# The pair form of the recurrence's right-hand side, made by ScalarE instead of VectorE

### Which function is being tuned?

```python
def step(state, inp):
    q_t, k_t, v_t, a_t, b_t = inp
    state = a_t[..., None, None] * state
    stored = jnp.einsum('bhij,bhj->bhi', state, k_t)
    delta = b_t[..., None] * (v_t - stored)
    state = state + jnp.einsum('bhi,bhj->bhij', delta, k_t)
    o_t = jnp.einsum('bhij,bhj->bhi', state, q_t)
    return (state, o_t)
_, outs = jax.lax.scan(step, state0, (qT, kT, vT, aT, bT))
...
h = _layernorm(x, axis=-1) * (1 + cb) + sb
```

### What was edited?

The pair form of the right-hand side leaves VectorE's list. ScalarE makes it at the end of its list of the step before, between the softmax's exponential and the second layer norm, by the helper `pair`, which stands in the kernel before: two copies, each scaled by a 0/1 column per partition (head_side). Per chunk these are four copies of 128 x 128 where VectorE had two products of 128 x 256.

```diff
--- before.py
+++ after.py
@@ -583,6 +583,12 @@
                             wait(act, "sc_done", e - 1)
                             act.activation(expl[:], logit[:], ACT.Exp, bias=nmax[:], accum_out=esum[:, 0:1]) \
                                 .then_inc(M["expl_done"], 1)
+                        later = r + 1
+                        if act_on(later):
+                            for h_ in range(2):
+                                wait(act, "rhsf_done", *half(later, h_))
+                                wait(act, "rturn_done", *half(later - 1, h_))
+                                pair(r_pair[:, units(h_)], rhs_f[:, units(h_)]).then_inc(M["rpair_done"], 1)
                         if act_on(o):
                             wait(act, "mean2_done", o)
                             wait(act, "xn2_done", o - 1)
@@ -766,13 +772,6 @@
                                 wait(v, "rpair_done", *half(r - 1, h_))
                                 v.tensor_tensor(out=rhs_f[:, units(h_)], in0=v4[:, kr, units(h_)], in1=banked(h_, KST),
                                                 op=ALU.subtract).then_inc(M["rhsf_done"], 1)
-                            for h_ in range(2):
-                                wait(v, "rhsf_done", *half(r, h_))
-                                wait(v, "rturn_done", *half(r - 1, h_))
-                                v.tensor_tensor(out=r_pair[:, units(h_)],
-                                                in0=bcast(rhs_f[:, units(h_)].unsqueeze(2), [P, HU, 2, C]),
-                                                in1=bcast(head_side[:].unsqueeze(1).unsqueeze(3), [P, HU, 2, C]),
-                                                op=ALU.mult).then_inc(M["rpair_done"], 1)
                             for h_ in range(2):
                                 wait(v, "rpair_done", *half(r, h_))
                                 wait(v, "rhs_done", *half(r - 1, h_))
```

### What did one profiled run look like?

How to read it: one execution, slowest core, us unless ns; L and a number is a source line. 1 busy time by engine, 2 the same in 40 slices (tenths; PEclk the granted TensorE clock), 3 DMA queues, 4 the chain that set the end, 5 groups by cost and what they waited for, 6 DMA issues and landing times. The chain is left out here.

```text
span 2840.8 us, 53178 instructions
## 1 busy us (share of the span) xinstructions
PE 2348.6 (83%) x18493; PEld 2239.3 (79%) x18493; DVE 2187.2 (77%) x5177; ACT 1284.4 (45%) x3372; POOL 1202.3 (42%) x1072
## 2 busy tenths in 40 slices
PE   3588888888888888888888888730399999999998
PEld 2488788787887888888888887720299999999998
DVE  2589999999999999999999999759745545555543
ACT  1344544545445454554544544220145445545553
POOL 2234444444444444444444444330144444444443
PEclk7799999999999999999999999865699999999999
DMA  1111121121112112112111211120023233233222
GB/s 51 27 28 39 37 46 38 37 46 39 37 38 42 40 37 46 37 36 47 37 38 37 43 40 35 33 91 30 19 46 71 42 75 75 44 70 75 46 44 29
DMA packets 346618, 125.58 MB, mean 44 GB/s; under 512 B 280929, under 2 KB 339761, under 8 KB 346225
## 3 DMA queue, kind: packets, MB, share of 16 engines
q1 hardware_dynamic: 321264, 88.48, 13.9%
q0 software_dynamic: 25088, 33.70, 7.3%
HBM read 54.69 MB, written 33.88 MB: 31 GB/s over the span
## 5 line engine op out<-in xcount | busy, mean ns | idle before, releaser
L1025 PEld LDWEIGHTS rec_banks<-ap,d_diag 128*128 128x128 f32 x2048 | 313.0, 245 | 174.8 <-issue 174.6
L1025 PE MATMUL rec_banks<-ap,d_diag 128*128 128x96 f32 x2048 | 321.2, 332 | 151.8 <-DVE d_diag L822 151.8
L1544 POOL DMA_INDIRECT out_dram<-ys,row_col x128 | 214.8, 1678 | 394.6 <-DVE ys L1313 375.0
L663 DVE TENSOR_TENSOR prod<-low,solved 128x2 f32<-128x2 f32 (+14 forms) x480 | 293.2, 611 | 5.8
L1425 PE MATMUL bank<-w_hi,act_lo 128*128 128x256 f32 x1024 | 288.3, 282 | 0.0
L1423 PE MATMUL bank<-w_hi,act_hi 128*128 128x256 f32 x1024 | 288.2, 281 | 0.0
L1424 PE MATMUL bank<-w_lo,act_hi 128*128 128x256 f32 x1024 | 288.1, 281 | 0.0
L1074 PE MATMUL gram<-mk,k_diag 128*128 128x96 f32 (+2 forms) x2048 | 251.9, 284 | 26.4 <-DMA k_diag<-k_pair 26.4
L1288 DVE TENSOR_TENSOR act_lo<-act_full,act_hi 128x512 fp32r<-128x512 f32 x256 | 174.9, 691 | 127.2 <-ACT act_hi L1386 127.0
L1074 PEld LDWEIGHTS gram<-mk,k_diag 128*128 128x128 f32 x2048 | 246.2, 200 | 29.0 <-DMA k_diag<-k_pair 29.0
L244 POOL TENSOR_TENSOR s_diag<-s_turn,pair_mask 128x1024 f32<-128x1024 f32 x64 | 178.0, 2782 | 146.7 <-DVE s_turn L842 146.7
(11 more groups left out here) (253 smaller groups left out, 6841.4 us busy)
## 6 DMA issues: line engine op xcount, KB each, us to landing
k_diag<-k_pair SPq DMA_DIRECT2D x256, 64.0 KB, 2.3
t_diag<-t_pair SPq DMA_DIRECT2D x128, 128.0 KB, 3.6
w_raw<-in_L_ffn_w_dram SPq DMA_DIRECT2D x16, 1024.0 KB
x<-in_L_attn_x_dram SPq DMA_DIRECT2D x64, 128.0 KB
xr<-in_L_attn_x_dram SPq DMA_DIRECT2D x64, 128.0 KB
out_dram<-x SPq DMA_DIRECT2D x64, 128.0 KB
h_rows<-h SPq DMA_DIRECT2D x64, 128.0 KB
tok<-h_rows,row_col POOLq DMA_INDIRECT x128, 2.8
```

What stands on the lines that cost most here:

```text
L663: v.tensor_tensor(out=pr, in0=bcast(a.unsqueeze(2), [P, 2, i, i]), in1=t, op=ALU.mult) \
L1025: ins = pe.matmul(twice(h_, j), d_diag[:, u].rearrange("p g i -> p (g i)"), repeated(moving), start=False, stop=True, skip_group_check=True)
L1544: pool.indirect_dma_start(out_rows, bass.IndirectOffsetOnAxis(ap=row_col[:, t, q:q + 1], axis=0), ys[:, q % RING, t, :], None, compute_op= ...
```

### What were the times without the change?

| | |
|---|---|
| time, median of 3 runs | 2849.72 us (2847.36 to 2850.61) |
| the profiled execution's own time | 2842.5 us |
| its span | 2840.8 us |
| busy over the span: PE, DVE, ACT, POOL | 83%, 77%, 45%, 42% |
| busy from 1000 to 1700 us (mixer): PE, DVE, ACT, POOL | 613.05, 655.28, 345.93, 325.07 us |
| r_pair on DVE | 128 operations, first at 143.9, last at 1846.7 us |

### What did the forecast say?

The prediction took VectorE to set the pace in the mixer's steps (busy 655.28 of 700 us). Handoff, 13 us more, against the side effect, 16 us less, summed to -3 us: 2847 us, range 2830 to 2866.

### Did it help?

Slower: a run takes 2.1% more time than it did.

| | before | after |
|---|---|---|
| time, median of 4 runs each | 2850.16 us | 2909.34 us |
| ratio, with 95% interval | | 1.0209 (1.0187 to 1.0230) |
| span of the profiled execution | 2840.8 us | 2910.2 us |

A forecast was written before the change was run, and what follows sets the result against it.

The forecast's parts named there:

- The handoff: Head of a mixer step, rhs_f to rhs: VectorE waits for ScalarE's copies, 0.2 us more a step, 13 us over 64.
- The side effect: At rhs: xn ends about 1.7 us later, GpSimd starts h after rhs; such a step gains up to 0.46 us.
- GpSimd's four operations will then meet later VectorE work: Later in the step: GpSimd meets other VectorE work, so the side effect counts as 0.25 us a step, 16 us gained.
- The delay itself goes no further: Later in the step: GpSimd and ScalarE both idle over a microsecond, so the delay was said to go no further.
- The way to the slow side: GpSimd's collision only moves to the solver's products, only handoffs count: about 2863 us; slower by over 0.2% had 0.37.

The follow-up runs named there:

- GpSimd let go early: The change, but GpSimd starts after the second layer norm's first small ScalarE step and scales x2 instead of xn2; 2852.73 us, ratio 1.0010.
- delay alone: Kernel before, VectorE's pair form kept; ScalarE makes the same four copies ahead of its second layer norm into an unread spare tile; 2915.04 us, ratio 1.0236.

### Why was the prediction wrong?

The prediction was 2847 us, in a range of 2830 to 2866; the kernel took 2909.34 us. The main cause is where GpSimd's work now falls. ScalarE's copies stand ahead of its second layer norm, GpSimd waits for that norm, and its products then start 1.7 us later in the step (in profiled steps 3.38 us behind the start of rhs_f, where it was 1.70), beside VectorE's short decay operations (16 columns each, ahead of d_diag, the operand that TensorE needs to update the state), which are held until GpSimd's operation ends. With the change left as it is and only GpSimd let go early, the kernel took 2852.73 us, against 2849.89 us for the kernel before on the same chip; with only the delay and no handoff it took 2915.04 us. With the change and its delay left as they are, and GpSimd's two products mk moved ahead of its layer norm, it took 2846.27 us.

The table adds up lines over the whole mixer, in us, from the traces' groups by line. The decay operations are w, den and ser as far as the series, without the reciprocal, and with them the solver's product low; most of them lie between rhs and d_diag. sc is the softmax's scaling at the end of a step, s_turn the transposes of the updated state (they need s_pair, ScalarE's copies of it), and stats the next layer norm's statistics of the loaded x. The last rows count the updates of the state by their length on TensorE:

| | before | change | delay alone | GpSimd let go early | GpSimd's products first |
|---|---|---|---|---|---|
| time | 2850 | 2909 | 2915 | 2853 | 2846 |
| VectorE: rhs | 61.4 | 28.9 | 28.9 | 58.9 | 28.9 |
| VectorE: decay operations | 184.1 | 233.6 | 241.4 | 183.5 | 184.9 |
| VectorE: sc | 14.8 | 14.8 | 14.8 | 14.8 | 45.6 |
| VectorE idle before s_turn and stats | 32.7 | 63.0 | 68.5 | 26.3 | 20.4 |
| TensorE idle before the state's update | 151.8 | 184.6 | 187.1 | 149.5 | 137.9 |
| mean of a product in that update, ns | 332 | 361 | 362 | 328 | 315 |
| updates of 3.7 to 3.8 us | 20 | 7 | 6 | 22 | 34 |
| updates of 5.4 us | 38 | 38 | 38 | 38 | 25 |
| updates of 6.3 to 7.0 us | 6 | 19 | 20 | 4 | 5 |

Point by point:

- The handoff. The prediction put the way from rhs_f to rhs at 1.95 us in place of 1.75; in a profiled step it is 1.99 us, with four copies in 1.28 us. Added up over the 64 chunks, the way from the start of rhs_f to that of rhs took 129.4 us after and 115.5 us before: 14 us more, where 13 were reckoned. The step was right. With GpSimd let go early, the same 14 us cost the whole kernel 3 us, while VectorE waited 6 us less at s_turn and stats than in the kernel before.
- The side effect's sign. The prediction saw that GpSimd would start after rhs, and that rhs would come free; it did, by 32.5 us. That is 0.5 us a step and in nearly all steps, where the prediction had it in some: it read the 1.02 us of rhs as 0.51 for each half and the median of 0.28 as halves that were not held, but in 60 of the 64 steps one half was held, for up to 0.83 us, and the other was not. The step that failed is the next: "GpSimd's four operations will then meet later VectorE work, so I count 0.25 us a step", a gain of 16 us. The decay operations took 49.5 us more, so the term that was counted as a gain of 16 us was a loss of 17. These operations are more dearly met: most have 0.17 us of work, each can be held for most of a GpSimd operation of 0.7 to 1.3 us, and several are held in a row.
- "The delay itself goes no further", which the prediction took from over a microsecond of idle time on GpSimd and ScalarE. This failed too: it went on through VectorE to TensorE. The decay operations lie ahead of d_diag, and TensorE waits for d_diag with nothing else to do, while it still had the projections to work on when rhs was the one that was held. So its idle time before the state's update went from 151.8 to 184.6 us, the update took longer, and VectorE waited 20 us more for s_pair behind it. VectorE, no longer held at rhs, also waited 10 us more at stats for the load of x (24.3 us in place of 14.3). Nothing was counted for either wait.

On VectorE's list these are 17 us for the collisions (49.5 less 32.5), 30 us for the two waits and 14 us for the handoff, 61 of the 69 us by which the two profiled executions differ; the rest is spread over small gaps and was not traced.

The way to the slow side that the prediction named was of this kind, a collision that only moves, but to the solver's products (the row products prod took 293.2 us before and 292.1 after; of the solver's only low grew, by 5 us) and at no price of its own, so 2863 us. It took the collision to be worth the same wherever it falls.

TensorE's part is read from this group of the change (count | busy us, mean ns | idle us before them, and what ended it), and from the clock by stretch in one of its steps (stretch and its length, busy us of each engine with instructions, granted clock, DMA share, GB/s):

```profile
L1024 PE MATMUL rec_banks<-ap,d_diag 128*128 128x96 f32 x2048 | 362.8, 361 | 184.6 <-DVE d_diag L821 184.5
```

```profile
core 0: us, PE busy (x) PEld busy (x) DVE busy (x) ACT busy (x) POOL busy (x), PEclk, DMA share, GB/s
974.80:978.10 3.30, 0.05 (x1) 0.00 (x0) 3.09 (x10) 2.25 (x5) 1.81 (x3) 0.94 0.00 0
978.10:979.00 0.90, 0.86 (x4) 0.89 (x5) 0.90 (x1) 0.00 (x0) 0.00 (x0) 0.50 0.00 0
...
983.00:984.00 1.00, 1.00 (x7) 1.00 (x6) 0.96 (x4) 0.00 (x0) 0.00 (x0) 0.50 0.55 89
```

After 3.3 us in which TensorE did next to nothing, the update of this step ran at 0.50 of the clock, 1.2 of 2.4 GHz, in each of the stretches shown up to 984.00, and took 6.82 us. In the next step, after 3.01 us of idle time, the same 32 products had a mean granted clock of 0.68:

```profile
1007.26:1012.67 5.41, 5.41 (x34) 5.41 (x35) 4.77 (x22) 3.60 (x9) 2.17 (x3) 0.68 0.15 24
```

All five traces have the update in these lengths, and the granted clock goes with them: it is 1.00 over every update of 3.7 to 3.8 us, 0.68 in the mean over those of 5.4 us, and 0.51 to 0.58 over those of 6.3 to 7.0 us. The longest were 6 of 64 before and 19 after. VectorE's longer wait for s_pair lies in them: 28.6 of the 38.7 us after fall in the 19 longest, 0.96 to 1.87 us in each, against 0.24 us at most in any of the 38 of 5.4 us; before, the 6 longest had 7.7 of 18.3 us. Over the five kernels the mean of a product rises with the idle time ahead of the update (table), but idle time alone does not settle a step: after, 3.28 us of it stood ahead of an update of 5.41 us and of one of 6.94. So the 20 us of longer wait go with the updates that ran almost wholly at the lower level; why the clock was low in just those steps is not shown, and no run held the clock and let the rest vary.

The Trainium skill, page "SBUF — State Buffer", section "Who interferes with whom", bears on the collisions. By it, a VectorE operation in a two-port mode, which those of one tensor and a scalar can enter, and a GpSimd operation exclude each other for a whole instruction; a VectorE operation with two SBUF inputs contends with a GpSimd instruction that reads SBUF; and one with at most one SBUF input outside such a mode does not contend. The traces agree: den and sc (one tensor and a scalar) end with GpSimd's operation, a half of rhs (two inputs in SBUF) took up to 0.83 us beside GpSimd's h and 0.29 at most without, and rhs_f (one input in PSUM) stayed between 272 and 289 ns in the kernel with GpSimd's products first, where nearly all its executions run beside one.

The Trainium skill, page "Perfetto Trace Analysis", section "Optimizing Scalar/DVE Operations", says that moving some work from a saturated VectorE to ScalarE may make sense. Here VectorE's list had nothing to do between rhs_f and the transposes, so the moved work came back as a wait: even with GpSimd let go early, the kernel gained nothing (2852.73 us against 2849.89).

### What carries over to other kernels?

When an operation is put into another engine's list, follow what stands behind it in that list to the engines that it releases, and look at what those will then run beside. In this kernel a collision between GpSimd and VectorE was priced by where it fell: at rhs, where TensorE still had other work, it cost 32.5 us in all; on a row of short operations ahead of the one that TensorE waits for, several were held one after another (49.5 us), and TensorE's longer idle time was paid again behind them as a wait on VectorE (20 us). Work that is moved off the busiest engine saves nothing if the next entry of that engine's list waits for it.

### What did the runs show of the hardware that was not expected?

- A short VectorE operation of one tensor and a scalar that meets a GpSimd operation under way can last until that ends, whatever its own size: a scaling of 128 x 8 elements took 0.23 us alone and 1.29 us beside a GpSimd product of 1.28 us.
- Transposes on VectorE were not held: the solver's transposes low of the Gram matrix, beside GpSimd's work in 31 of 32 executions before and 30 after, took 1039 to 1080 ns before and 1044 to 1083 after; one in each kernel that had no GpSimd work beside it took 1054 and 1068.
- GpSimd's products pay too: the smaller mk took 0.64 us beside VectorE's transposes in a step of the kernel before, and 1.24 us beside the solver's product and den in a step of the change.
- One and the same row of 32 products on TensorE took 3.7 to 3.8 us, 5.4 us or 6.3 to 7.0 us, at a mean granted clock of 1.00, 0.68 and 0.51 to 0.58.
